# Half of the drive on GpSimd in two of 32 scan steps, one PSUM bank for the replicated step, and new orders of the side work

**Trace summary.** One profiled execution on the slowest core, in us unless ns is written; L12 is line 12 of the kernel. 1 busy time (PEld: TensorE's weight loads), 2 busy tenths in 40 slices (PEclk: granted clock), 3 DMA queues, 4 the chain that ended last, 5 costly groups with the idle time before them and its releaser, 6 DMA issues.

```text
span 243.6 us, 2747 instructions; the slowest of 8 cores (238.4 to 243.6 us)
## 1 busy us (share of the span) xinstructions
PE 186.9 (77%) x786; PEld 87.5 (36%) x786; DVE 198.1 (81%) x272; ACT 165.3 (68%) x283; POOL 122.1 (50%) x54
## 2 busy tenths in 40 slices
PE   0878996378869959944795784748899989996993
PEld 0853442123335413411252332312255343453633
DVE  0770479999999999999999999999999999008041
ACT  2216899999987999873488579952698326493630
POOL 0300000399966786767578665576469953500000
PEclk9986999589989995985598897955999997996898
DMA  6800044967894865595297585179005000170000
GB/s 129 250 0 0 0 111 121 213 112 176 207 205 84 178 151 129 131 202 114 68 206 166 126 162 93 32 161 187 0 2 117 12 1 1 24 136 3 0 16 16
DMA packets 18872, 24.61 MB, mean 101 GB/s; under 512 B 2430, under 2 KB 18218, under 8 KB 18858
## 3 DMA queue, kind: packets, MB, share of 16 engines
q1 hardware_dynamic: 18570, 24.28, 47.1%
q10 hardware_dynamic: 288, 0.16, 0.2%
HBM read 22.29 MB, written 2.15 MB: 100 GB/s over the span
## 4 chain that ended last, share of the span: by engine, by line
DVE 43%; issue 25%; PE 22%; DMA 7%; ACT 1%; DVEq 0%; SPq 0%
DVE states L1002 22%; PE ps_job L511 18%; DVE ps_b L988 14%; DMA spread_w<-bc_scratch 4%; DVE x_or_prod L904 2%; DVE h L846 2%; DMA x_or_prod<-in_x 2%; PE ps_du L511 2%; PE ps_b L511 2%; DVE yz L1013 1%; DMA bc_scratch<-weight_t 1%; DVE stats L849 0%; ACT h L710 0%; ACT weight_t L791 0%; DVE x_or_prod L917 0%
## 5 line engine op out<-in xcount | busy, mean ns | idle before, releaser
L1069 POOL TENSOR_TENSOR states<-states,bcrep 128x1500 f32<-128x1500 f32 (+1 forms) x32 | 106.1, 3322 | 72.6 <-DVE states L1002 36.3
L1002 DVE TENSOR_TENSOR_SCAN states<-dec,ps_b 128x750 f32<-128x750 f32 x64 | 107.0, 1701 | 0.0
L818 ACT ACTIVATE dec<-drep,decay 128x374 f32<-128x374 f32 x112 | 57.7, 599 | 12.8 <-DVE states L1002 12.8
L988 DVE TENSOR_TENSOR ps_b<-ps_du,bcrep 128x750 f32<-128x750 f32 x64 | 57.6, 932 | 0.3 <-PE ps_du L511 0.3
L511 PE MATMUL ps_du<-du,w_sel_d 128*128 128x375 f32 x64 | 30.1, 555 | 19.3 <-DVE ps_b L988 19.2
L689 ACT ACT_TABLE_LOAD x34 | 43.6, 1283 | 1.3 <-PEq L1092 0.7
L511 PE MATMUL ps_job<-eun,w_w 128*128 128x375 f32 x52 | 24.7, 590 | 5.6 <-DVE logits L939 2.6
L695 ACT ACTIVATE hidden<-ps_job,w_cols 128x375 f32<-128x375 f32 x26 | 14.7, 572 | 15.8 <-PE ps_job L511 15.6
L511 PE MATMUL ps_job<-states,w_sum_n 128*32 128x375 f32 x256 | 24.7, 530 | 0.7 <-POOL states L1069 0.5
L511 PEld LDWEIGHTS ps_du<-du,w_sel_d 128*128 128x128 f32 x64 | 11.3, 205 | 34.1 <-issue 31.7
L511 PE MATMUL ps_job<-un,w_conv_rep 128*128 128x375 f32 x32 | 13.1, 546 | 4.4 <-DVE un L879 2.2
(11 more groups left out here) (132 smaller groups left out, 219.1 us busy)
## 6 DMA issues: line engine op xcount, KB each, us to landing
bcrep<-bc_scratch SPq DMA_DIRECT2D x28, 375.0 KB, 7.0
drep<-delta_scratch SPq DMA_DIRECT2D x28, 187.5 KB, 4.4
spread_w<-bc_scratch SPq DMA_DIRECT2D x6, 375.0 KB, 7.1
delta_scratch<-delta SPq DMA_DIRECT2D x7, 187.5 KB, 3.6
x_or_prod<-in_x SPq DMA_DIRECT2D x2, 375.0 KB, 5.6
bcrep<-bc_scratch SPq DMA_DIRECT2D x4, 187.5 KB, 4.4
w_w<-in_w SPq DMA_DIRECT2D x1, 512.0 KB, 3.7
bc_scratch<-bc SPq DMA_DIRECT2D x8, 46.9 KB, 3.6
```

The source lines that it names most:

```text
L818: ins = act.activation(dec[:, step % DEC_SLOTS, k * T + 1:k * T + T], drep[:, n % 2, g, seg(r)], ACT.Exp, scale=decay[:, 1, at:at + 1])
L988: v.tensor_tensor(ps_b[:, part].rearrange("p (a b) -> p a b", b=T), ps_du[:, step % 2, 0:T].unsqueeze(1).to_broadcast([P, NG // 2, T]), bc ...
L1002: v.tensor_tensor_scan(states[:, step % ST_SLOTS].rearrange(flat)[:, part][:, order], dec[:, step % DEC_SLOTS, r + i * half:r + i * half + ...
L1069: g.tensor_tensor(states[:, step % ST_SLOTS, part], states[:, step % ST_SLOTS, part], bcrep[:, n % 2, 1, part], ALU.mult)\
```

**Old kernel.**

| | before |
|---|---|
| time, median of 3 runs | 244.99 us |
| profiled execution, span of its slowest core | 243.6 us (cores 238.4 to 243.6 us) |
| busy: PE / DVE / ACT / POOL | 186.9 / 198.1 / 165.3 / 122.1 us |
| DVE busy from 50 to 190 us of the span | 139.93 of 140 us |
| DVE busy in 205 to 215 us, and 215 to 225 us | 2.20 us, 5.24 us |
| longest waits of DVE after the scans | 8.7 us, 8.2 us, 2.9 us |
| wait of DVE for the replicated `du`, all steps | 0.3 us |

**Reference program.**

```python
def step(h, inp):
    u_t, dt_t, B_t, C_t = inp
    h = jnp.exp(dt_t[:, :, None] * A) * h + (dt_t * u_t)[:, :, None] * B_t[:, None, :]
    y = jnp.einsum('bdn,bn->bd', h, C_t)
    return (h, y)
...
top2_vals, top2_idx = jax.lax.top_k(probs, 2)
...
h = jax.nn.gelu(xf @ w1 + bb1, approximate=False)
y = h @ w2 + bb2
return (acc + we[:, None] * y, None)
```

**Change tried.** Two steps of 32, 26 and 27, form `POOL_DRIVES`. In them VectorE makes only the first half of the drive. For the second half TensorE replicates `du` into a job bank (`rep`), ScalarE copies it to SBUF (`du_copy`), and GpSimd multiplies it with B straight into the slot of `states` (`drive`). ScalarE makes the decays of that half in PSUM (`near`), and VectorE scans the two pieces of 375 one by one in place. These decays lie in the third bank of `ps_b` and in the new bank `ps_far`; `ps_du` has one bank instead of two, and the second half of `ps_b` begins at column 768. TensorE now replicates `du` for a step after the whole drive of the step before it, where it used to be one step ahead. The orders of all engines and of the transfers are new, and the gating operations of VectorE are placed one by one. The diff, cut:

```diff
@@ constants @@
+HALF_AT = (0, 768)
@@ BEFORE['pe'], BEFORE['act'], their ends @@
-        ('brep', 1), ('brep', 3), ('spread', 0), ('spread', 3), ('brep', 0), ('du', 0), ('x', 2)],
+        ('var', 0), ('var', 1), ('x', 0), ('x', 1), ('z', 0), ('brep', 1), ('brep', 2), ('dt', 1), ('dt', 0),
+        ('bc', 0), ('brep', 3), ('spread', 0), ('brep', 0)],
-        ('spread', 3), ('x', 2), ('spread', 1)],
+        ('var', 1), ('x', 0), ('x', 1), ('z', 0), ('dt', 1), ('dt', 0), ('bc', 0), ('spread', 0), ('spread', 3),
+        ('spread', 2), ('spread', 1)],
@@ BESIDE['pe'], parts @@
-        0: [('du', 1), ('spread', 2), ('spread', 1)],
...
-        29: [('sum', 6)],
-        30: [('hid', 2, 2), ('exp', 1, 1), ('hid', 2, 3), ('exp', 1, 3), ('exp', 1, 0), ('hid', 2, 1), ('logit', 2),
-            ('hid', 2, 6), ('hid', 2, 4), ('exp', 1, 2)],
-        31: [('hid', 2, 5), ('sum', 7), ('trans', 2), ('out', 3), ('late',), ('hid', 2, 0), ('ecen', 3),
-            ('hid', 2, 7), ('base', 1), ('evar', 3), ('exp', 2, 0), ('exp', 2, 1), ('exp', 2, 2), ('exp', 2, 3),
...
+        0: [('du', 0), ('spread', 3), ('spread', 2)],
+        1: [('spread', 1), ('x', 2), ('cen', 2)],
...
+        25: [('rep', 27), ('rep', 26), ('sum', 5)],
+        27: [('exp', 0, 0), ('exp', 0, 2), ('exp', 0, 3), ('exp', 0, 1), ('out', 2), ('hid', 1, 3)],
...
+        30: [('exp', 1, 1), ('evar', 2), ('sum', 6)],
+        31: [('logit', 2), ('exp', 1, 0), ('hid', 2, 2), ('hid', 2, 6), ('exp', 1, 3), ('hid', 2, 3), ('hid', 2, 1),
+            ('hid', 2, 4), ('exp', 1, 2), ('hid', 2, 5), ('sum', 7), ('trans', 2), ('out', 3), ('hid', 2, 0),
+            ('ecen', 3), ('evar', 3), ('late',), ('hid', 2, 7), ('base', 1), ('exp', 2, 2), ('exp', 2, 0),
+            ('hid', 3, 4), ('logit', 3), ('exp', 2, 1), ('exp', 2, 3), ('hid', 3, 3), ('hid', 3, 5), ('hid', 3, 0),
...
@@ BESIDE['act'], BESIDE['pool'], parts @@
+        21: [('hid', 0, 6), ('trans', 0), ('rep', 26)],
+        23: [('exps', 1)],
+        24: [('rep', 27), ('near', 26)],
+        26: [('near', 27)],
...
-        25: [('du', 7), ('gather', 0, 0), ('gather', 0, 1), ('gather', 0, 2)],
+        24: [('drive', 26)],
+        25: [('drive', 27), ('gather', 0, 0), ('gather', 0, 1), ('gather', 0, 2)],
...
@@ module @@
+def drives_before(step):
+    return 2 * step - pool_drives_before(step)
+
+
+def pool_drives_before(step):
+    return sum(s < step for s in POOL_DRIVES)
@@ build @@
+        du_copy = sb("du_copy", [P, 2, T])
...
-        ps_du = ps("ps_du", [P, 2, 512])
+        ps_du = ps("ps_du", [P, 512])
+        ps_far = ps("ps_far", [P, 512])
         ps_b = ps("ps_b", [P, 3 * 512])
         ps_job = ps("ps_job", [P, BANKS, 512])
 
-        of_token = ps_b[0:CT, NG * T:NG * T + CHUNKS]
+        of_token = ps_b[0:CT, HALF_AT[0] + NG // 2 * T:HALF_AT[0] + NG // 2 * T + CHUNKS]
...
-            return ps_b[:, 512 * (at - BANKS):512 * (at - BANKS) + 512] if at < BANKS + 2 else ps_du[:, at - BANKS - 2]
+            if at < BANKS + 2:
+                return ps_b[:, 1024 * (at - BANKS):1024 * (at - BANKS) + 512]
+            return ps_du if at == BANKS + 2 else ps_far
...
+        def near_bank(k):
+            return ps_b[:, 1024:1024 + T] if k == NG // 2 else ps_far[:, 0:T]
...
             def read_delta(n):
                 sp.wait_ge(dl_out[n], 16)
                 wait(sp, decay_ready, DG * (n - 2))
+                wait(sp, near_decay, NG // 2 * pool_drives_before(DG * (n - 1)))
...
-                wait(sp, drive_ready, 2 * DG * (n - 1))
+                wait(sp, drive_ready, drives_before(DG * (n - 1)))
+                wait(sp, pool_driven, pool_drives_before(DG * (n - 1)))
                 wait(sp, weighted, DG * (n - 1))
...
+                elif kind == "rep":
+                    wait_du(pe, n // DG)
+                    m = mm(to[:, 0:T], w["sel_d"][:, n % DG], du[:, n // DG % RING], start=True, stop=True)
...
@@ -626,8 +668,8 @@
                 at, before = PLACE[entry]
                 if before:
                     pe.wait_ge(job_taken[at], before)
-                elif at >= BANKS + 2:
-                    pe.wait_ge(drive_ready, 2 * STEPS)
+                elif at == BANKS + 2:
+                    pe.wait_ge(drive_ready, drives_before(STEPS))
                 elif at >= BANKS:
                     pe.wait_ge(state_ready, 2 * STEPS)
@@ -651,8 +693,8 @@
                 if step == 0:
                     wait_loaded(pe, "sel_d")
                 wait_du(pe, n)
-                wait(pe, drive_ready, 2 * (step - 1))
-                mm(ps_du[:, step % 2, 0:T], w["sel_d"][:, g], du[:, n % RING], start=True, stop=True).then_inc(du_rep, 1)
+                wait(pe, drive_ready, drives_before(step))
+                mm(ps_du[:, 0:T], w["sel_d"][:, g], du[:, n % RING], start=True, stop=True).then_inc(du_rep, 1)
@@ -674,8 +716,8 @@
                 job(entry)
             wait_loaded(pe, "sum_n")
             for step in range(STEPS):
-                if 0 < step < STEPS - 1:
-                    replicate_du(step + 1)
+                if step:
+                    replicate_du(step)
                 for entry in BESIDE["pe"].get(step, []):
                     job(entry)
@@ -752,6 +794,12 @@
                                              scale=decay[:, 1, n * NG + k:n * NG + k + 1])
                         if k == NG - 1:
                             ins.then_inc(taken(entry), 1)
+                elif kind == "rep":
+                    number = pool_drives_before(n)
+                    wait(act, pool_driven, number - 1)
+                    take(entry, du_copy[:, number % 2])
+                elif kind == "near":
+                    near_decays(n)
@@ -813,11 +861,23 @@
                 act.wait_ge(d_in[n % 2], 16 * NN * (n // 2 + n % 2))
                 wait(act, state_ready, 2 * (step - DEC_SLOTS + 1))
                 table(NATURAL)
-                for k in range(NG):
+                for k in range(NG // 2 if step in POOL_DRIVES else NG):
                     at = (r * DG + g) * NG + k
                     ins = act.activation(dec[:, step % DEC_SLOTS, k * T + 1:k * T + T], drep[:, n % 2, g, seg(r)], ACT.Exp,
                                          scale=decay[:, 1, at:at + 1])
                 ins.then_inc(decay_ready, 1)
+
+            def near_decays(step):
+
+                n, g = divmod(step, DG)
+                r = n % 2
+                act.wait_ge(d_in[n % 2], 16 * NN * (n // 2 + n % 2))
+                act.wait_ge(state_ready, 2 * step)
+                table(NATURAL)
+                for k in range(NG // 2, NG):
+                    at = (r * DG + g) * NG + k
+                    act.activation(near_bank(k), drep[:, n % 2, g], ACT.Exp, scale=decay[:, 1, at:at + 1])\
+                       .then_inc(near_decay, 1)
@@ -984,9 +1034,12 @@
                         for k in range(NG // 2):
                             wait_taken(v, ("brep", NG // 2 * i + k))
                     wait(v, state_ready, 2 * step - 1 + i)
-                    part = slice(i * half, i * half + half)
-                    v.tensor_tensor(ps_b[:, part].rearrange("p (a b) -> p a b", b=T),
-                                    ps_du[:, step % 2, 0:T].unsqueeze(1).to_broadcast([P, NG // 2, T]),
+                    at = HALF_AT[i]
+                    if i and step in POOL_DRIVES:
+                        between(step, i)
+                        break
+                    v.tensor_tensor(ps_b[:, at:at + half].rearrange("p (a b) -> p a b", b=T),
+                                    ps_du[:, 0:T].unsqueeze(1).to_broadcast([P, NG // 2, T]),
                                     bcrep[:, n % 2, 0, NG // 2 * i:NG // 2 * i + NG // 2], ALU.mult).then_inc(drive_ready, 1)
                     between(step, i)
                 if n == 0:
@@ -996,13 +1049,27 @@
                 if step >= ST_SLOTS:
                     wait_job(v, ("sum", (step - ST_SLOTS) // DG))
                 for i in range(2):
-                    v.wait_ge(drive_ready, 2 * step + 1 + i)
-                    part = slice(i * half, i * half + half)
                     order = slice(None) if r == 0 else slice(None, None, -1)
+                    if i and step in POOL_DRIVES:
+                        scan_in_place(step, order)
+                        between(step, 2 + i)
+                        break
+                    v.wait_ge(drive_ready, drives_before(step) + 1 + i)
+                    part, at = slice(i * half, i * half + half), HALF_AT[i]
                     v.tensor_tensor_scan(states[:, step % ST_SLOTS].rearrange(flat)[:, part][:, order],
                                          dec[:, step % DEC_SLOTS, r + i * half:r + i * half + half][:, order],
-                                         ps_b[:, part][:, order], 0.0, ALU.mult, ALU.add).then_inc(state_ready, 1)
+                                         ps_b[:, at:at + half][:, order], 0.0, ALU.mult, ALU.add).then_inc(state_ready, 1)
                     between(step, 2 + i)
+
```

(104 more changed lines are left out.)

81 lines of the change are left out of this document (42 added, 39 removed).

**After the run.** Slower: a run takes 2.5% more time than it did.

The changed kernel took 251.94 us (median of 6 executions, 249.59 to 254.30), the kernel before beside it 245.33 us (244.63 to 245.91): a ratio of 1.025 with a 95% interval of 1.019 to 1.031. Forecast were 243.5 us and at most 246.2 us. A second set on another occasion gave 254.23 us against 244.44 us. The interval rests on the few executions in which both dies ran alike, and the medians on all.

A forecast was written before the change was run, and what follows sets the result against it. VectorE was taken to bound the kernel from first step to last scan, TensorE before it; 1.86 - 0.2 + 0.75 - 0.2 - 0.7 = 1.5 us gain gave 243.5 us, range 241.0 to 246.2.

The forecast's parts named there:

- the work that VectorE loses: Steps 26 and 27: two drive halves leave VectorE, 1.86 us less, with 0.2 us allowed for extra scan starts.
- I allow 0.7 us of such waits: Steps: allowance for replications under two scans, PSUM decays waiting in steps 26 and 27, and a later sum: 0.7 us.
- The row with 0.3 us of waiting for `du`: Profile before, first step to last scan: replicated du was said to make VectorE wait 0.3 us in all.
- The late sum that the forecast named: Steps: the sum of unit 6 moves a step later, close to the scan reusing its slot; within the 0.7 us.
- The rival that was named: Steps: TensorE busy when the bank frees, VectorE waits about 0.4 us in ten steps; 247.0 us; chance of slower 0.25.
- the start: Before the first step: one spread left behind, first drive about 0.75 us earlier; ScalarE's decay order may return 0.2 us.
- the part behind the scans: After the last scan: the chain of TensorE and the weights' transfer, 8.67 and 8.86 us, keeps its length.
- the 1.5 us that the forecast counted on: Whole kernel: net gain forecast, 1.86 - 0.2 + 0.75 - 0.2 - 0.7 = 1.5 us.

The follow-up runs named there:

- first two-bank kernel: Changed kernel with two banks for the replicated du, one step ahead, without the two GpSimd steps, new orders kept: 259.52 us against 244.97 us, ratio 1.060.

**Why the prediction was wrong.**

**Main cause.** The kernel became slower because VectorE, which sets the pace of the 32 steps, now stands still in them: 5.2 us on cores at full clock, against 0.4 us before, and 8.7 us on the pair of cores at a clock of 0.81. Four kernels tell the single bank for the replicated `du` from the new orders of the jobs. Idle time of VectorE in the steps, mean of the full cores: 0.4 us with two banks and the old orders; 22.7 us with one bank and the old orders (three jobs shifted by one list), which took 267.8 us against 245.0 us; 4.9 us with one bank and the new orders, without the GpSimd steps; 4.3 us with two banks and the new orders, also without the GpSimd steps and with `du` of two units made earlier. So one bank takes TensorE's lead of one step, which the old orders cannot do without. The new orders take back most of that, but have waits of their own, which giving the second bank back hardly changes: they make the sums of states and one transfer of B and C so late that VectorE waits for those. With these jobs put one list earlier in the changed kernel, the waits of the scans fell from 1.9 to 0.4 us, those of the drives rose from 1.5 to 10.4 us, and the kernel took 259.3 us. Whether other orders could keep one bank free of waits stays open.

**Held, if a little smaller: the work that VectorE loses.** The forecast took 1.86 us for two halves of the drive and gave back 0.2 us for smaller scans. Two halves in a row take 1.79 us and the scan behind them begins 1.70 us after the first, as neighbouring instructions overlap, so 1.86 us was some 0.16 us too much. The four scans of 375 columns take 907 ns each, 3.63 us against 3.40 us, so 0.2 us was right. Against the same kernel without the GpSimd steps, the idle time taken off on both sides (175.0 - 4.9 and 173.9 - 5.2 us), VectorE's steps are 1.4 us shorter. The net is 1.1 us, since the waits grow by 0.3 us. Against the kernel before (169.4 - 0.4 us) only 0.3 us of the 1.4 us are left. The one-bank kernel without the GpSimd steps needs 1.1 us more outside its waits than the kernel before, for the same instructions. That an instruction behind a wait no longer overlaps the one before it would fit, and is not shown.

**The step that failed: "I allow 0.7 us of such waits".** This term was to cover the single bank, the decays that wait in PSUM and one later sum. VectorE's waits in the steps grew by 4.9 us on cores at full clock (5.24 less 0.38 us), seven times as much. The row with 0.3 us of waiting for `du` was read as a sign that the second bank was hardly needed. That wait was the first drive's alone, and inside the steps there was none because TensorE ran one step ahead. The replication takes 0.9 us and has the 3.4 us of two scans to hide in, but TensorE has to be free just then, and it works through its list in order: in the old orders with one bank it once came 6.5 us after the bank was free. The late sum that the forecast named, of unit 6, made VectorE wait on no core of the profile. The sums of units 1 and 3 and B and C of step 8 did, up to 1.2, 1.5 and 1.6 us on full cores, and the decays in PSUM up to 1.1 us.

**The rival that was named was closer.** It had VectorE wait 0.4 us in ten steps for `du`, 4 us in all, ending at 247.0 us. The amount was nearly right and the object mostly wrong, which is luck in part: on a full core with 7.8 us of idle time the bank itself took 0.8 us. On the pair at 0.81 it took 2.5 to 3.0 us of 8.7 us.

**Missed: the start.** 0.75 us were forecast for one spread less ahead of the first drive; the first drive came at 35.1 us against 35.2 us on average. On one core (4) TensorE came to its first projection 0.3 us later, at 24.28 against 23.98 us, and to the first replication only 0.3 us earlier. The cores of one execution differ by 1.7 us here (34.5 to 36.2 us before), so one profile of each kernel doesn't show where the 0.75 us went.

**Missed: the part behind the scans.** It was to keep its length and became 2.6 us shorter on cores at full clock, 34.1 against 36.7 us, in every kernel with the new orders. This gain is larger than the 1.5 us that the forecast counted on, and the steps used it up: +4.5 - 2.6 and -0.1 us at the start are near the +1.6 us of the mean full core (the parts are rounded).

**Not foreseen: a pair of cores at a clock of 0.81.** In 18 of 19 executions of the changed kernel at least one pair of neighbouring cores was granted about 0.81 on average, in 1 of 28 of the kernel before. In those 18 executions the last core at that level ended at 247.7 to 254.0 us of span. In the one execution without such a pair the changed kernel took 248.6 us. So, as far as one execution tells, about 3.4 us of the loss against 245.3 us come with the waits alone, and the rest, 3 to 6 us, with the pair. With two banks and the old orders the pair seems to cost less: the one execution of the kernel before that had it took 247.0 us against a median of 245.3 us, and one with only the start changed took 249.0 us against 246.1 us. Two executions don't show that the lost lead makes the difference. The orders of the steps bring the pair and not the start: the changed kernel with the old start had it in 5 of 6 executions, the kernel before with the new start in 1 of 10. Neither the single bank nor the GpSimd steps are needed for it: the new orders with two banks and without these steps had it in 5 of 5. Which part of the orders brings it stays open.

**What to carry to other kernels.**

- A buffer whose consumer never waits may still be needed. Before one of two banks is given up, look how far ahead the producer runs and what stands in its queue: with an engine that works in order, the price is set by the lists between two fills (22.7 us in ten to twelve waits here), not by the 0.9 us of one fill.
- Orders that were fitted to one set of buffers don't carry over: in the new orders the second bank gained only 1.0 us of the steps, and old orders with one bank lost 22.7 us.
- Judge a kernel by its slowest core over many executions, not by the core that runs undisturbed: the changed kernel's best core, 239.1 us, was about as good as before (238.4 us), while its slowest ended at up to 254.0 us.

**What the runs showed of the hardware.**

TensorE's granted clock showed a level of 0.81, between half and full, and it fell on pairs of neighbouring cores (0 and 1, 2 and 3, 4 and 5, 6 and 7). Stretches of 20 us without half clock, on core 7 and on core 4 of the changed kernel's profiled execution (stretch, length, busy time of PE, its weight loads, DVE, ACT and POOL, granted clock, DMA share, GB/s):

```profile
60.00:80.00 20.00, 17.52 (x68) 7.76 (x69) 19.09 (x19) 17.55 (x31) 14.70 (x6) 0.81 0.81 166
192.00:212.00 20.00, 18.86 (x93) 9.51 (x92) 19.17 (x23) 10.16 (x18) 14.96 (x6) 1.00 0.26 41
```

```profile
60.00:80.00 20.00, 16.24 (x72) 7.54 (x70) 20.00 (x19) 18.03 (x33) 13.84 (x5) 1.00 0.77 150
```

Core 7 has 0.81 from 60 to 80 us and 1.00 from 192 to 212 us, and core 4 has 1.00 in the first of these stretches. The matmuls show it too, in the listing of TensorE's line in that stretch for core 7 and then for core 4 (ns, least, median, most):

```profile
L550 PE MATMUL ps_du<-du,w_sel_d x6: 557/559/646, 63.0 to 74.6; 128*128 128x375 f32 x6
```

```profile
L550 PE MATMUL ps_du<-du,w_sel_d x8: 476/479/553, 60.9 to 79.3; 128*128 128x375 f32 x8
```

559 ns against 479 ns is a factor of 1.17. On cores 6 and 7 of this execution the level lasted from 30 us to 191 us, broken by stretches at half clock, and it ended 21 us before the last scan. It is not bound to the steps. In seven pairs profiled, of six executions with the new orders, it began at 29 to 31 us five times and at 73 to 75 us twice, and its end came 158.6 to 161.5 us after its start each time. Of the two late ones one was on cores 6 and 7 of the changed kernel, at 1.00 from 54 to 72 us and at 0.81 from 215 to 231 us, behind the last scan.

The Trainium skill, "TensorE: Matmul & The Clock Gate", section "Seeing it yourself", tells of a peak-current limiter that grants 13 of 16 clock pulses, 81.2%, once three cores of a die run dense matmuls, and says that it takes the whole die. The size of 0.81 agrees with these rows. The reach doesn't: all eight cores ran the same steps, and here two of a die's four cores were at 0.81 and the other two, 4 and 5, were not; only 5 of the 18 executions of the changed kernel with the level had it on all four cores of a die. If these steps are dense in its sense, then by the page's rule both kernels would have had it on whole dies in every execution. The measurement decides.

How often it comes depends on the order of the same work. On the chip where most of these kernels ran, the changed kernel had it in 12 of 13 executions, the new orders on two banks in 5 of 5, the changed kernel with its late jobs earlier in 3 of 6 and with the old start in 5 of 6, the kernel before in 1 of 20 and with the new start in 1 of 10. On another chip it came in 1 of 4 executions with one bank, the new orders and no GpSimd steps, and in none of 8 of the first two-bank kernel and the one with the old orders on one bank. The changed kernel was not run there, so the chip may have a part in it.
